# Decoder on one core: attention scores from fp32 rows, four heads on 128 partitions, in place of bf16 splits

**Trace summary.** One profiled execution on the slowest core, in us unless ns is written; L12 is line 12 of the kernel. 1 busy time (PEld: TensorE's weight loads), 2 busy tenths in 40 slices (PEclk: granted clock), 3 DMA queues, 4 the chain that ended last, 5 costly groups with the idle time before them and its releaser, 6 DMA issues.

```text
span 1180.1 us, 12173 instructions
## 1 busy us (share of the span) xinstructions
PE 835.3 (71%) x4350; PEld 516.9 (44%) x4352; DVE 652.5 (55%) x1508; ACT 356.1 (30%) x549; POOL 235.0 (20%) x230
## 2 busy tenths in 40 slices
PE   1899393597988899997987994659489831183116
PEld 1444152164655644683456974216356521131114
DVE  5434938675863221233154237567377387678876
ACT  1456422064545311103330001306255630051023
POOL 4405084010111000013149404501111200000000
PEclk9999696588989999998998597758799965586557
DMA  6122098956910100003030007495693000000002
GB/s 212 54 89 90 0 112 124 157 58 75 100 50 3 72 0 1 0 1 107 1 103 4 1 1 94 84 146 56 59 89 35 3 1 0 0 1 0 0 1 72
DMA packets 113015, 60.56 MB, mean 51 GB/s; under 512 B 38112, under 2 KB 110560, under 8 KB 112704
## 3 DMA queue, kind: packets, MB, share of 16 engines
q1 hardware_dynamic: 111424, 58.95, 31.1%
q0 software_dynamic: 1536, 0.87, 0.4%
HBM read 44.68 MB, written 15.07 MB: 51 GB/s over the span
## 4 chain that ended last, share of the span: by engine, by line
PE 49%; DVE 22%; issue 16%; DMA 8%; ACT 2%; POOL 1%; SPq 1%; DVEq 0%; POOLq 0%
PE ps L1186 14%; PE ps L1325 7%; PE ps L1197 6%; PE ps L1367 6%; DVE m_neg L849 4%; DVE xn L749 4%; PE ps L1269 4%; PE ps L1257 3%; DMA arena<-m_dram 3%; DMA m_dram<-m_rows 3%; PE ps L1251 2%; PE ps L1285 2%; DVE stats L739 1%; DMA arena<-q_dram 1%; PE ps L1308 1%
## 5 line engine op out<-in xcount | busy, mean ns | idle before, releaser
L849 DVE TENSOR_REDUCE m_neg<-ps 128x2 f32<-128x512 f32 x256 | 159.8, 684 | 66.1 <-PE ps L1251 66.0
L650 ACT ACTIVATE xn<-ps 128x512 f32<-128x512 f32 x256 | 134.8, 601 | 136.8 <-PE ps L1257 136.3
L1186 PE MATMUL ps<-arena,wA 128*128 128x512 f32 x352 | 155.2, 603 | 19.5 <-DVE arena L825 19.5
L1251 PE MATMUL ps<-arena 97*128 97x256 bf16 x512 | 116.3, 319 | 31.7 <-DMA arena<-q_dram 27.2
L1257 PE MATMUL ps<-arena 100*128 100x256 bf16 x512 | 101.5, 291 | 49.8 <-DMA arena<-m_dram 46.2
L1186 PEld LDWEIGHTS ps<-arena,wA 128*128 128x128 f32 x352 | 68.2, 195 | 105.2 <-issue 84.4
L1427 PE MATMUL ps<-part,ones_f 128*128 128x3 f32 (+1 forms) x76 | 22.3, 364 | 117.6 <-DVE xn L962 108.4
L1175 PE MATMUL ps<-ident,xn 128*128 128x128 f32 x192 | 36.6, 364 | 71.4 <-DVE xn L749 71.4
L1325 PE MATMUL ps<-arena,wB 128*128 128x512 f32 x192 | 82.6, 592 | 0.0
L1257 PEld LDWEIGHTS ps<-arena 100*128 100x128 bf16 x512 | 49.4, 103 | 74.6 <-issue 35.0
L1251 PEld LDWEIGHTS ps<-arena 97*128 97x128 bf16 x512 | 48.4, 107 | 68.0 <-DVE m_neg L849 29.4
(11 more groups left out here) (171 smaller groups left out, 1337.2 us busy)
## 6 DMA issues: line engine op xcount, KB each, us to landing
arena<-k_dram SPq DMA_DIRECT2D x96, 128.0 KB, 9.0
arena<-q_dram SPq DMA_DIRECT2D x96, 128.0 KB, 6.9
q_dram<-arena SPq DMA_DIRECT2D x8, 768.0 KB, 7.3
k_dram<-wB SPq DMA_DIRECT2D x4, 768.0 KB, 4.0
k_dram<-arena SPq DMA_DIRECT2D x4, 768.0 KB, 3.7
wA<-in_w_rglru SPq DMA_DIRECT2D x1, 2304.0 KB, 12.5
x<-in_x SPq DMA_DIRECT2D x4, 512.0 KB, 5.5
wB<-in_ctx_T SPq DMA_DIRECT2D x4, 512.0 KB, 7.6
```

The lines of the kernel that those rows point to most:

```text
L650: nc.scalar.activation(probs[:, u % 2, :, h % 4, :], ps[:, bank, :].rearrange("p (k q) -> p k q", k=2), ACT.Exp, scale=DH ** -0.5 if n els ...
L849: nc.vector.tensor_reduce(m_neg[:, b % 2, :, h], ps[:, bank, :].rearrange("p (q k) -> p q k", q=2), AX.X, ALU.max, negate=True).then_inc(s ...
L1186: last = nc.tensor.matmul(ps[:, 2 * g + m, :], wt[:, k, m * P:(m + 1) * P], st[:, k, tok(g)], start=(i == 0), stop=(i == total - 1))
L1251: last = nc.tensor.matmul(ps[:, bank, qt * S:(qt + 1) * S], q[0:R_MAX, h, qt * P:(qt + 1) * P], k[0:R_MAX, h, :], start=True, stop=True)
```

**Timings so far.**

| stretch, us | what runs | PE busy | VectorE busy | ScalarE busy | GpSimd busy | PEclk |
|---|---|---|---|---|---|---|
| 138 to 175 | end of the recurrence, layer 0 | 37.0 | 18.5 | 6.6 | 24.8 | 0.94 |
| 175 to 214 | layer norm, query split, stacking | 12.4 | 29.6 | 9.4 | 14.7 | 0.65 |
| 214 to 384 | attention of layer 0 | 142.6 | 107.6 | 79.2 | 22.6 | 0.86 |
| 587 to 617 | keys and values of layer 1 | 27.8 | 14.9 | 9.4 | 13.7 | 1.00 |
| 744 to 773 | queries of layer 1, split, stacking | 18.4 | 10.7 | 11.5 | 11.3 | 0.79 |
| 773 to 949 | attention of layer 1 | 138.7 | 107.9 | 78.7 | 24.2 | 0.86 |

**Computes.**

```python
def _L0_xattn_ref(query, key, value, W_out, b_out):      # key = value = context
    q, k, v = (a.reshape(N, L, 16, 16) for a in (query, key, value))
    attn = softmax(einsum('nqhd,nkhd->nhqk', q, k), axis=3)
    return einsum('nhqk,nkhd->nqhd', attn, v).reshape(N, Lq, 256) @ W_out.T + b_out

def _L1_xattn_ref(x, context, context_mask, q_w, q_b, kv_w, kv_b, proj_w, proj_b):
    q = (x @ q_w + q_b).reshape(b, n, 16, 16)
    k, v = split(context @ kv_w + kv_b)
    attn = einsum('bnhd,bshd->bhns', q, k) * 16 ** -0.5
    attn = softmax(where(context_mask, -inf, attn), axis=-1)
    return einsum('bhns,bshd->bnhd', attn, v).reshape(b, n, c) @ proj_w + proj_b
```

**Patch.** Queries and keys stay fp32 and in SBUF. Token-major queries (`xa`) have 32 columns for each head: 16 features, in layer 1 a column with the mask's -1e30, and a column for the negated maximum, which the P1 reductions write. Four heads are transposed at once onto 128 partitions, before P1 (QA) and, with the maxima in place, again before P2 (QB). A head's score matmul then contracts 16 to 18 rows of one group of 32 partitions, at `tile_position=(32j, 0)`. A step of the order holds two such jobs on different row groups, whose halves alternate. The keys of layer 0, and the values with their padding, come ready from DRAM (the layout is made on the host); keys and queries of layer 1 are made token-major, and the keys are transposed. The splits, the DRAM buffers, MT and GpSimd's part of the attention go; P1 runs six units ahead.

```diff
-LEAD = HG + 3
+LEAD = HG + 2
+RING = {"P1": "x", "P2": "y", "O": "z", "QA": "z", "QB": "z", "OT": "z", "XT": "z", "PJ": "z"}
...
+        if u + LEAD < units:
+            for j in range(4):
+                steps.append((p2(u, j), p1(u + LEAD, (j + 2) % 4)))
+                if hg == 3 and j == 0 and b + 1 < NB:
+                    steps += [(("QB", b + 1, 0),), (("QB", b + 1, 1),)]
...
 # sync: loads of layer 0 after h_done
-            for b in range(NBUF):
-                stack(0, b, "k")
+            kT0 = slots(2, 2)
+            for j in range(4):
+                sp.dma_start(kT0[HP * j:HP * j + DH + 1, :], ctx_kT[j, :, :]).then_inc(k0_loaded, 16)
+            for t in range(0, NT, 4):
+                sp.dma_start(ATT[0]["v"][:, t:t + 4, :, :].rearrange("p t h e -> p t (h e)"),
+                             ctx_v[P * t:P * (t + 4), :].rearrange("(t p) e -> p t e", p=P)).then_inc(v0_loaded, 16)
...
 # scalar, attention
+                    elif kind in ("QA", "QB"):
+                        act.wait_ge(s["z_filled"], i + 1)
+                        nc.scalar.activation(A["qT"][:, b % NBUF, 2 * h:2 * h + 2, :].rearrange("p g t -> p (g t)"), ps[:, bank, :],
+                                             ACT.Copy).then_inc(s[kind + "_done"], 1)
...
 # vector, attention: the maxima go into xa
-                        nc.vector.tensor_reduce(m_neg[:, b % 2, :, h], ps[:, bank, :].rearrange("p (q k) -> p q k", q=2), AX.X, ALU.max,
+                        m_neg = A["xa"][b // 4][:, 2 * b % 8:2 * b % 8 + 2, h, MAX_COL[n]]
+                        nc.vector.tensor_reduce(m_neg, ps[:, bank, :].rearrange("p (q k) -> p q k", q=2), AX.X, ALU.max,
                                                 negate=True).then_inc(s["P1_done"], 1)
...
 # tensor, attention
-                        for qt in range(2):
-                            last = nc.tensor.matmul(ps[:, bank, qt * S:(qt + 1) * S], q[0:R_MAX, h, qt * P:(qt + 1) * P],
-                                                    k[0:R_MAX, h, :], start=True, stop=True)
+                def scores(job, half):
+                    kind, b, h = job
+                    rows_ = slice(HP * (h % 4), HP * (h % 4) + (MAX_COL[n] if kind == "P1" else MAX_COL[n] + 1))
+                    q, k = A["qT"][rows_, b % NBUF, h // 4], A["kT"][h // 8][rows_, h // 4 % 2, b * S:(b + 1) * S]
+                    still, moving = (q, k) if kind == "P1" else (k, q)
+                    return nc.tensor.matmul(ps[:, ORDER[job][1], half * S:(half + 1) * S], still[:, half * P:(half + 1) * P], moving,
+                                            start=True, stop=True, tile_position=(HP * (h % 4), 0))
...
+                        for half in range(2):
+                            for job in step:
+                                last = scores(job, half)
+                                if half:
+                                    last.then_inc(s[RING[job[0]] + "_filled"], 1)
...
+                    if kind in ("QA", "QB"):
+                        if kind == "QB":
+                            pe.wait_ge(s["P1_done"], H * (b + 1))
...
+                        for g in range(2):
+                            for q in range(2):
+                                t = 2 * b % 8 + q
+                                src = A["xa"][b // 4][:, t, 8 * h + 4 * g:8 * h + 4 * g + 4, :].rearrange("p h e -> p (h e)")
+                                last = nc.tensor.transpose(ps[:, bank, (2 * g + q) * P:(2 * g + q + 1) * P], src, ident[:, :])
...
 # tensor, keys and values of layer 1
-                features(g, qk_w[:, :, 1], ctxT, k1_mm)
...
+                if g:
+                    pe.wait_ge(k1_done, g)
+                tokens(g, qk_w[:, :, 1], ctxT, KD, k1_mm, 0)
+                if g:
+                    pe.wait_ge(v1_done, g)
+                tokens(g, v_w, ctxT, KD, v1_mm, 1)
+                pe.wait_ge(k1_done, g + 1)
+                for t in range(TG):
+                    if g:
+                        pe.wait_ge(kT_done, TG * (g - 1) + t + 1)
+                    for hg in range(HG):
+                        last = nc.tensor.transpose(ps[:, 4 + t, hg * P:(hg + 1) * P],
+                                                   ka[:, t, 4 * hg:4 * hg + 4, :].rearrange("p h e -> p (h e)"), ident[:, :])
+                    last.then_inc(kT_mm, 1)
...
-                features(g, qk_w[:, :, 0], xn4T, q1_mm)
-            pe.wait_ge(rest_done, nth("q1", NG))
+                tokens(g, qk_w[:, :, 0], xn4T, KD, q1_mm)
+            pe.wait_ge(q1_done, NG)
```

More of the change, by code:

```diff
@@ L1 @@
+import itertools
 import numpy as np
@@ L33 @@
 (C_BXF, C_BGXF, C_BGAF, C_AF, C_BXB, C_BGXB, C_BGAB, C_AB, C_BOF, C_BOB, C_BU, C_BG, C_LNG, C_LNB) = range(0, 28, 2)
-C_QB, C_KB = 28, 30
-NCOL = 32
-R_LD, R_WOUT, R_D, R_V, R_PROJ = range(5)
+NCOL = 28
+R_LD, R_WOUT, R_D, R_V, R_PROJ, R_Q, R_K = range(7)
+NROW = 7
 def quantile_place(n):
@@ L78, in p1, with p2, first @@
         return ("P1", u // HG, 4 * (u % HG) + j)
[L80 to L84, removed]
+    def p2(u, j):
+        return ("P2", u // HG, 4 * (u % HG) + j)
+    def first(u):
+        return [(p1(u, 0), p1(u, 1)), (p1(u, 2), p1(u, 3))]
+    steps = [(("QA", 0, 0),), (("QA", 0, 1),)]
+    for u in range(HG):
+        steps += first(u)
+    steps += [(("QA", 1, 0),), (("QA", 1, 1),)]
+    for u in range(HG, LEAD):
+        steps += first(u)
+        if u == HG:
+            steps += [(("QB", 0, 0),), (("QB", 0, 1),)]
     for u in range(units):
         b, hg = u // HG, u % HG
[L87 to L92, removed]
+        if hg == 1 and b + 2 < NB:
+            steps += [(("QA", b + 2, 0),), (("QA", b + 2, 1),)]
+        if u + LEAD < units:
[3 more added lines that the diff above has]
+                    steps += [(("QB", b + 1, 0),), (("QB", b + 1, 1),)]
+        else:
+            steps += [(p2(u, 0), p2(u, 1))]
+            if hg == 3 and b + 1 < NB:
+                steps += [(("QB", b + 1, 0),), (("QB", b + 1, 1),)]
+            steps += [(p2(u, 2), p2(u, 3))]
         if u:
-            jobs.append(("O", (u - 1) // HG, (u - 1) % HG))
+            steps.append((("O", (u - 1) // HG, (u - 1) % HG),))
         if b:
-            jobs += {0: [], 1: [("OT", b - 1, 0), ("OT", b - 1, 1)], 2: [("XT", b - 1, 0)], 3: [("PJ", b - 1, 0)]}[hg]
-    last = NB - 1
-    return jobs + [("O", last, HG - 1), ("OT", last, 0), ("OT", last, 1), ("XT", last, 0), ("PJ", last, 0)]
+            steps += {0: [], 1: [(("OT", b - 1, 0),), (("OT", b - 1, 1),)], 2: [(("XT", b - 1, 0),)], 3: [(("PJ", b - 1, 0),)]}[hg]
+    e = NB - 1
+    return steps + [(("O", e, HG - 1),), (("OT", e, 0),), (("OT", e, 1),), (("XT", e, 0),), (("PJ", e, 0),)]
 def attention_order():
     ring_n, kind_n, table, held = {}, {}, {}, {}
-    for job in attention_jobs():
+    for job in itertools.chain.from_iterable(attention_steps()):
         kind = job[0]
@@ L137, in decoder @@
         wB = sb("wB", [P, 5120])
-        rows = sb("rows", [P, 5, D])
+        rows = sb("rows", [P, NROW, D])
         cols = sb("cols", [P, NCOL])
@@ L201, in decoder @@
         ATT = []
-        for q0, k0, v0, s0 in (((0, 1), (2, 3), 4, 7), ((3, 6), (4, 5), 0, 7)):
-            scr = slots(s0)
-            stack = [[slots(i).bitcast(bf16).rearrange("p (b h t) -> p b h t", b=2, h=H)[:, j] for i in at for j in range(2)] for at in (q0, k0)]
+        for x0, k0, v0 in (((0, 1), (2, 3), 4), ((3, 5), (2, 4), 0)):
+            scr = slots(7)
             ATT.append(dict(
-                q=stack[0], k=stack[1], q_slots=q0, k_slots=k0,
+                xa=[slots(i).rearrange("p (t h e) -> p t h e", t=8, h=H) for i in x0],
+                kT=[slots(i).rearrange("p (g t) -> p g t", g=2) for i in k0],
+                qT=slots(6).rearrange("p (n g t) -> p n g t", n=NBUF, g=HG),
                 v=slots(v0, 2).rearrange("p (t h e) -> p t h e", t=NT, h=H),
@@ L210, in decoder @@
                 xoT=scr[:, 3072:4096].rearrange("p (b k t) -> p b k t", b=2, k=KD)))
[L212 to L225, removed]
+        ka = slots(5)[:, 2048:4096].rearrange("p (t h e) -> p t h e", t=TG, h=H)
         probs = xn[:, :, :].rearrange("p t d -> p (t d)").rearrange("p (b k j q) -> p b k j q", b=2, k=2, j=4)
@@ L265, in decoder @@
         wA1_loaded, att1_w_loaded, ffn1_w_loaded = sem("wA1_loaded"), sem("att1_w_loaded"), sem("ffn1_w_loaded")
[L266 to L280, removed]
+        v0_loaded, k0_loaded, ctxT_loaded = (sem(n) for n in ("v0_loaded", "k0_loaded", "ctxT_loaded"))
         consts_set = sem("consts_set")
@@ L320, in _ @@
             ctx_f = ctx_T.rearrange("(k p) t -> p k t", p=P)
-            for g in range(2):
-                sp.dma_start(ctx_in_sb[g], ctx_f[:, :, tok(g)]).then_inc(ctx_loaded[g], 16)
-            sp.dma_start(rows[:, :, :], rows_in.unsqueeze(0).broadcast_to([P, 5, D])).then_inc(consts_loaded, 16)
+            sp.dma_start(rows[:, :, :], rows_in.unsqueeze(0).broadcast_to([P, NROW, D])).then_inc(consts_loaded, 16)
```

(171 more changed lines are left out.)

148 lines of the change are left out of this document (15 added, 133 removed).

**Outcome.** Slower: a run takes 14.1% more time than it did.

After the change the kernel took 1356.94 us (median of four, 1348.73 to 1374.91), before it 1185.82 us in the same session: a ratio of 1.1415, 95% interval 1.1332 to 1.1498. It became 171 us slower.

A forecast was written before the change was run, and what follows sets the result against it. Around both attentions the kernel waits for data to be prepared; inside, TensorE bounds it, with waits for maxima from DRAM. Terms -19 (start), -10 (layer 1), -10 (bodies), +5 (key order) make -34 us, so 1153 us, range 1120 to 1215.

The forecast's parts named there:

- An fp32 matmul of 256 columns takes 0.22 us when alone: Attention bodies: cost of one fp32 score matmul, from 56.1/256; paired, the 2.86 us unit was to stay as long.
- Two jobs of a step run side by side: Attention bodies: if two jobs on different row groups overlap, a pair of matmuls takes about 0.22 us.
- Sixteen more transposes a batch cost 2.7 us: Attention bodies: extra transposes cost 4 x 0.67 = 2.7 us a batch, 21 us in an attention.
- Waits go, 15 to 20 us in an attention: Attention bodies: waits like the 6.8 us for the maxima go, some 15 to 20 us in an attention.
- About 19 us go: Before layer 0's attention: split, stores and stacking go, first query transposes fit under the layer norm; about 19 us gained.
- The tighter key order: Layer 1: its keys get a tighter order with 64 transposes, about 5 us lost.
- 10 go: Before layer 1's attention: token-major projections, bias adds and one transpose still take some 18 us, so 10 us gained.
- The strongest way to the other side: Attention bodies: paired matmuls do not overlap, unit takes 4.5 us, kernel about 1240 us; slower by over 1% given 0.18.

**Why the prediction was wrong.**

Forecast were 1153 us (1120 to 1215), faster; measured were 1356.94, against 1185.82 before. **The main cause is the fp32 score products on 16 to 18 rows:** with only their operands read as bf16, all else as changed, the kernel took 1160.0 us, 197 us less. They cost twice over: more TensorE time at full clock, and a lower clock, which with all 32 rows of each group in the calls gave back 80 us.

The account, by stretches of the profiles (us; the two middle kernels are the changed one with its layer-0 keys loaded as 16 + 1 rows, with and without score calls that contract 32 rows):

| stretch | before | 16 + 1 and 32 rows | 16 + 1 | after (its profile) | bf16 products |
|---|---|---|---|---|---|
| up to attention 0 | 214.0 | 173.0 | 173.1 | 232.5 | 231.6 |
| attention 0 | 169.8 | 222.4 | 261.3 | 279.0 | 165.6 |
| between | 388.5 | 362.2 | 362.8 | 364.5 | 362.8 |
| attention 1 | 175.8 | 224.4 | 266.5 | 266.5 | 166.9 |
| rest | 232.0 | 232.4 | 230.7 | 230.7 | 230.4 |

With the two bodies of the third column, the loss is 18.5 (start) + 101.2 (bodies at nearly full clock, 446.8 against 345.6) + 81.0 (clock, 527.8 against 446.8) - 25.7 (between) - 1.3 (rest) = 173.7 us; 171 were measured. In the 101.2 us, TensorE's busy time grows by 129.5 us (142.6 to 204.9 and 139.4 to 206.7), of which the new transposes are 42.8 and most of the rest are score products, and its idle time falls by 28.3.

- **"An fp32 matmul of 256 columns takes 0.22 us when alone."** This is the step that failed first. The row divides busy time by recorded instructions, and an fp32 call is recorded as two: a call takes 0.44 us alone, where a bf16 call takes 0.12. The sum had half of that, and so a unit of four heads that stayed as long as before. The reading of O at 0.06 for each matmul has the same fault: O has eight calls in 1.00 us, 0.125 each, which is still well under 0.44, so that its column groups overlap stands. The Trainium skill, "FP8 and Floating Point Precision", section "TensorE Precision Notes", says that true FP32 takes four passes through the array. The trace agrees: 0.44 is 3.7 times 0.12.
- **"Two jobs of a step run side by side."** Right, and better than thought: sixteen calls took 5.00 us on different row groups and 13.95 on one, at the same half clock. The Trainium skill, "TensorE: Matmul & The Clock Gate", Part 3, gives 3.07 times for four row tiles of 512 columns. Here it is 2.8, with fp32 and 256 columns. Even so a unit's sixteen calls take 3.11 us at full clock (259.32 to 262.43 us with 32 rows), where sixteen bf16 calls took 1.86: over 32 units some 40 us in an attention, an estimate. It fits TensorE's busy time in layer 0: 62.3 us more, 22.3 of them the new transposes.
- **"Sixteen more transposes a batch cost 2.7 us."** This term, 21 us in an attention, was right: a transpose is recorded once, eight of them take 1.0 to 1.2 us at full clock, and with 32 rows in the score calls all 128 of an attention took 22.3 us in layer 0 and 20.5 in layer 1. But the lead-in, from the first matmul of the attention to the first P2, grew from 24.4 to 44.4 us in layer 0, at half clock in both: there the reductions now wait for the score products. These are read from rows; no run took the transposes away.
- **"Waits go, 15 to 20 us in an attention."** Near: TensorE's idle time fell from 27.2 to 17.3 us in layer 0 and from 36.4 to 17.6 in layer 1 (keys as 16 + 1 rows).
- **The clock was not in the sum at all.** Before the change the bodies had 0.92 after the lead-in, the changed ones 0.75 to 0.77. With 32 rows in each call they had 0.94 to 0.98, and the kernel went from 1296.7 to 1216.5 us.
- **"About 19 us go" ahead of layer 0.** Instead 18.5 came. The work did go: with the keys loaded as 16 + 1 rows, attention starts at 173.1 us, 41 earlier than before. Of these 41, 15.8 lie ahead of the end of the recurrence's output matmuls (181.6 to 165.8), a gain that the forecast did not count: the recurrence's first matmuls start at 22.1 us, before at 35.2. The load of the keys as 17 rows, at some 25 GB/s, hid that and held the start until 232.5. The forecast gave the new loads no term.
- **Layer 1.** The tighter key order cost 3.8 us (34.6 against 30.8), 5 were forecast. "10 go" ahead of its attention: from the first transposes to the first reduction 6.4 went (28.9 to 22.5). That 21 went in all, from the end of the recurrence's output matmuls to the first reduction (55.2 to 34.0), is luck: four normalisations just before took 14.51 us beside fills on GpSimd and take 1.28 without them, which the forecast did not have.
- **The strongest way to the other side**, 1240 us if the matmuls on different row groups do not overlap, named the right place, TensorE in the bodies, and a wrong reason: overlap did not fail.

**What to carry to other kernels.**

Take the cost of a call from the calls in the code, not from the number of recorded instructions: an fp32 matmul is recorded twice, an fp32 transpose once. A contraction over few rows is cheap only if its clock stays up, so look at the granted clock of a stretch before and after, and at a line whose code did not change (O took 1.86 and 1.00 us). When staged transfers are replaced by one plain load, cost its shape as well as its bytes: 17 rows made a 2 MB load take some 80 us.

**What the runs showed of the hardware.**

- **With more rows in each fp32 call the granted clock was higher, and a busy TensorE did not raise it by itself.** In the changed kernel TensorE was busy 20.00 of 20 us at 0.50, half clock, from 280 to 300 us. For the same 16 calls on one group of 16 to 18 rows it was granted 0.55, over 128 rows 1.00 (13.95 and 6.91 us); on four groups with 16 to 18 rows 0.76, with 32 rows 0.96. Up to the first P2 of layer 0, 32 rows had 0.50 like 16 to 18, so the rows are not all of it. The bf16 products on 16 to 18 rows, beside which O and the transposes were a larger share of TensorE's work, had 0.90 to 0.92; the type and that share were not tried apart. The Trainium skill, "TensorE: Matmul & The Clock Gate", Part 1, says that the default state is throttled and that activity releases the throttle. Where activity is read as busy time, the stretch from 280 to 300 us disagrees.
- **A transfer of 17 rows ran at about 25 GB/s**, the same rows as 16 + 1 at 79 to 210 GB/s in their first slices. The Trainium skill, "DMA: Bandwidth & Descriptors", section "Why a DMA increments its semaphore by 16 and not by 1", says that a transfer is spread over the largest number of engines up to 16 that divides its slowest dimension, which is 1 for 17. Both rates fit that; no run here counted the engines.
- **VectorE's normalisations were long while GpSimd worked.** Before the change, four normalisations stood in the chain for 14.51 us while GpSimd filled rows; after it, without the fills, they take 1.28. Beside 7.04 us of additions on GpSimd they took 7.45 us (187.85 us). That GpSimd held them is argued from these times; no run took the fills away alone. GpSimd's timeline before, the chain before, and the chain after:

```profile
729.33 14.33 POOL L450 MEMSET arena<- 4x4096 f32 x4
```

```profile
729.30 14.51 DVE xn L749 x4
```

```profile
855.33 1.28 DVE xn L562 x4
```
